# Token router of a two-layer tower: the experts of the tiles are worked out right after the counts instead of behind the one-hot rows

### What does this kernel compute?

```python
# layer 0: E = 8, one expert a token
probs = softmax(xt @ Ws + bs);  routes = argmax(probs);  prob_max = max(probs)
h = gelu(einsum('td,edf->etf', xt, W1) + b1);  y = einsum('etf,efd->etd', h, W2) + b2
out = y[route of the token] * prob_max

# layer 1: E = 4, two experts a token
logits = xm @ gate_w.T + gate_b
topv, topi = top_k(logits, 2);  gates = softmax(topv)
for e in range(4):
    he = gelu(xm @ exp_w1[e] + exp_b1[e]);  oe = he @ exp_w2[e] + exp_b2[e]
    moe_out += comb[..., e:e+1] * oe
```

### What does the change do?

In `router_dve` the three instructions that work out the tiles' experts, with their signal, move from behind the one-hot rows to right behind the running sum `TINC` that they read. The line that sets `nt` and `w` moves with them. Nothing is added and nothing is left out. The weights' transfers are issued by the sync engine, whose code is the same.

```diff
             c(v.tensor_copy(TF[:, te], TI[:, te]))
             c(v.tensor_tensor_scan(TINC[:, te], ones[:, te], TF[:, te], 0.0, ALU.mult, ALU.add))
+            nt, w = NT[l], 2 * NT[l]
+            c(v.tensor_tensor(GE[:, 0:nt, te], iota[:, 0:nt].unsqueeze(2).broadcast_to([P, nt, E]),
+                              TINC[:, te].unsqueeze(1).broadcast_to([P, nt, E]), ALU.is_ge))
+            c(v.tensor_reduce(TEF[:, 0:nt], GE[:, 0:nt, te], AX, ALU.add))
+            v.tensor_scalar(TE[:, 0:nt], TEF[:, 0:nt], float(E - 1), None, ALU.min).then_inc(sem("tile_experts"), 1)
             c(v.tensor_tensor(TB[:, te], TINC[:, te], TF[:, te], ALU.subtract))
...
             c(v.tensor_reduce(SLF[:, 0:KB], POS[:, :].rearrange("p (e b) -> p b e", e=E), AX, ALU.add))
-            nt, w = NT[l], 2 * NT[l]
...
             for n in range(KB):
                 v.tensor_scalar(OLO[:, n, :], iota[:, :], LOF[:, n:n + 1], None, ALU.is_equal).then_inc(sem("slot_onehot"), 1)
 
-            c(v.tensor_tensor(GE[:, 0:nt, te], iota[:, 0:nt].unsqueeze(2).broadcast_to([P, nt, E]),
-                              TINC[:, te].unsqueeze(1).broadcast_to([P, nt, E]), ALU.is_ge))
-            c(v.tensor_reduce(TEF[:, 0:nt], GE[:, 0:nt, te], AX, ALU.add))
-            v.tensor_scalar(TE[:, 0:nt], TEF[:, 0:nt], float(E - 1), None, ALU.min).then_inc(sem("tile_experts"), 1)
             v.wait_ge(sem("slots_placed"), 1)
```

### What does the profiler show before the change?

One profiled execution on the slowest core, in us unless ns is written; L12 is line 12 of the kernel. 1 busy time (PEld: TensorE's weight loads), 2 busy tenths in 40 slices (PEclk: granted clock), 3 DMA queues, 4 the chain that ended last, 5 costly groups with the idle time before them and its releaser, 6 DMA issues. The chain is left out here.

```text
span 1345.7 us, 22868 instructions
## 1 busy us (share of the span) xinstructions
PE 1134.2 (84%) x7544; PEld 649.1 (48%) x7544; DVE 718.3 (53%) x1270; ACT 687.5 (51%) x1351; POOL 268.7 (20%) x460
## 2 busy tenths in 40 slices
PE   3789999999974999675348999999998983799992
PEld 2453333333363888531225333333336562688882
DVE  2688888888463000165467888888861137000003
ACT  3457777777831333145035777777784221333330
POOL 4232110011002344210012311111101000344431
PEclk9999999999985999888568999999999996799997
DMA  7033222222013566402213222222201012466665
GB/s 111 6 43 37 37 36 33 31 32 36 2 47 105 170 194 198 129 0 31 34 47 48 29 34 37 36 36 36 35 3 37 0 43 70 149 190 198 182 187 164
DMA packets 63411, 96.60 MB, mean 72 GB/s; under 512 B 21220, under 2 KB 41444, under 8 KB 63092
## 3 DMA queue, kind: packets, MB, share of 16 engines
q1 hardware_dynamic: 56308, 81.90, 27.8%
q0 software_dynamic: 7040, 13.90, 3.8%
HBM read 61.98 MB, written 13.04 MB: 56 GB/s over the span
## 5 line engine op out<-in xcount | busy, mean ns | idle before, releaser
L689 DVE TENSOR_REDUCE arena<-PS 128x1 f32<-128x1024 f32 x384 | 453.3, 1214 | 63.3 <-PE PS L535 63.1
L628 ACT ACTIVATE arena<-PS 128x512 f32<-128x512 f32 x768 | 420.5, 602 | 125.6 <-PE PS L548 117.4
L548 PE MATMUL PS<-arena 99*128 99x512 bf16 x768 | 261.2, 382 | 6.5 <-ACT arena L628 3.6
L535 PE MATMUL PS<-arena 96*128 96x512 bf16 x768 | 230.9, 381 | 10.6 <-DVE arena L449 8.0
L560 PE MATMUL PS<-arena 128*32 128x256 f32 x3072 | 206.2, 385 | 0.0
L1088 DVE TENSOR_TENSOR arena<-PS,arena 128x384 f32<-128x384 f32 x34 | 19.0, 558 | 306.1 <-PE PS L1027 306.1
L548 PEld LDWEIGHTS PS<-arena 99*128 99x128 bf16 x768 | 72.2, 96 | 169.1 <-ACT arena L628 93.2
L1027 PE MATMUL PS<-arena 128*128 128x192 f32 x816 | 141.6, 330 | 1.6 <-DVE arena L1088 1.6
L1027 PEld LDWEIGHTS PS<-arena 128*128 128x128 f32 x816 | 131.7, 190 | 12.8 <-issue 12.8
L560 PEld LDWEIGHTS PS<-arena 128*32 128x32 f32 x3072 | 80.4, 109 | 111.9 <-ACT arena L628 56.6
L1065 ACT ACTIVATE arena<-PS,arena 128x256 f32<-128x256 f32 x204 | 78.0, 481 | 86.9 <-PE PS L1017 86.9
(11 more groups left out here) (172 smaller groups left out, 1033.9 us busy)
## 6 DMA issues: line engine op xcount, KB each, us to landing
arena<-in_moe_w SPq DMA_DIRECT2D x68, 576.0 KB, 4.3
arena<-arena SPq DMA_DIRECT2D x96, 96.0 KB, 2.7
arena<-arena SPq DMA_DIRECT2D x96, 64.0 KB, 2.7
arena<-yrows SPq DMA_DIRECT2D x12, 384.0 KB, 5.6
arena<-in_moe_b SPq DMA_DIRECT2D x34, 96.0 KB
arena<-arena SPq DMA_DIRECT2D x96, 32.0 KB, 2.4
arena<-arena SPq DMA_DIRECT2D x192, 1.5 KB
xrows<-arena SPq DMA_DIRECT2D x2, 1536.0 KB, 6.3
```

The source lines that it names most:

```text
L535: last = pe.matmul(PS[:, SQ_BANK[x % 2] + half, :], KQ[1][s][0:KA, qb * P:(qb + 1) * P], KQ[0][s][0:KA, half * 512:(half + 1) * 512], star ...
L548: pe.matmul(PS[:, bank, :], KQ[0][s][:, kb * P:(kb + 1) * P], KQ[1][s][:, half * 512:(half + 1) * 512], start=True, stop=True).then_inc(se ...
L628: act.activation(PR[:, x % 8, half * 512:(half + 1) * 512], PS[:, sk_slot(x, half)[0], :], ACT.Exp, scale=HD ** -0.5).then_inc(sem("k_take ...
L689: v.tensor_reduce(MX[:, s, qb:qb + 1], PS[:, SQ_BANK[x % 2]:SQ_BANK[x % 2] + 2, :].rearrange("p a b -> p (a b)"), AX, ALU.max)\
```

### How long did it take before?

| | before |
|---|---|
| median of 3 runs | 1348.4 us (1347.21 to 1349.49) |
| the profiled execution | 1347.27 us, its span 1345.7 us |
| PE busy | 1134.2 us, 84% of the span |
| DVE busy | 718.3 us, 53% |
| ACT busy | 687.5 us, 51% |
| POOL busy | 268.7 us, 20% |
| router chain on DVE, layer 0 and layer 1 | ends at 414.3 us and at 1140.0 us |
| first product of a tile (L1015), layer 0 and layer 1 | starts at 427.76 us and at 1155.26 us |

### Did it help?

Faster: a run takes 0.73% less time than it did.

The kernel after takes 1337.28 us (median of 5 runs, 1336.39 to 1341.12) against 1348.12 us before (5 runs, 1345.67 to 1349.49). The ratio is 0.9927, 95% interval 0.9912 to 0.9941, which is 8.0 to 11.9 us less. The profiled execution took 1336.39 us, its span is 1334.8 us against 1345.7 us.

What follows compares the result with a forecast made beforehand. The prediction took TensorE's wait for gathered rows, whose gathers share the DMA engines with the weights, as the bound. Gains of 5.3 to 7.7 us less 0.9 us gave 5.6 us: 1342.8 us, range 1339.8 to 1345.6 in 8 of 10 cases.

Steps and rivals of the forecast that it cites:

- What waits: Between each router's end and a tile's first product, TensorE was said to wait for gathered rows, not for weights.
- How early the weights go: Weights issued about 12 us earlier in layer 0, 15 us in layer 1, and in before the gathers start.
- What the freed gathers give: Gathers landing sooner before the first products: 3.3 to 4.5 us gained in layer 0, 2.0 to 3.2 in layer 1.
- the later tokens: The three moved instructions delay the one-hot rows, so tokens come about 0.45 us later per layer, 0.9 us in all.
- What holds back the second tile in layer 1: In layer 1 the second tile's gathers, issued 2.5 us later, may hold back some tenths of the gain.
- What the start gains reaches the end: After the start TensorE is busy without gaps, so the start's whole gain was said to shorten the kernel.
- The sum: Gains of both layers less 0.9 us: between 4.4 and 6.8 us less, taken as 5.6 us.
- The strongest way to the other side: First gathers slow by themselves (cold queue, four at once), leaving only the later tokens: 1349.3 us; no separate chance given.

### Why was the prediction wrong in size and right in mechanism?

**The main cause.** The first two tiles' weights (2.5 MB, issued by the sync engine) shared the DMA engines with the four gathers that the first products wait for. Working out the experts early lets these weights go while VectorE still builds the one-hot rows and the DMA engines are idle (share 0.00 before). The gathers of layer 0 then land in 2.6 us in the median, from 7.3 us. With the experts early but the weights held back to their old time, the kernel was at 1.0003 of the time before (0.9991 to 1.0015) against 0.9927 with them early. With the kernel before and only the weights put behind the gathers, a gather again took 2.66 us. With half of the weights held back, the four gathers of layer 0 took 5.5, 5.7, 3.9 and 3.8 us, and the first product of the layer came 2.3 us sooner than before instead of 4.8 us. So the cause is shown from three sides.

**What waits: right.** The prediction said that TensorE waits for gathered rows and not for weights. In the kernel after the two waits of layer 0 for gathers shrank from 10.25 + 2.15 us to 5.46 + 1.39 us, and in neither kernel does a product wait for weights. The first of these waits in the kernel before:

```profile
423.63 1.09 PE L1005 MATMUL PS<-ident,arena 128*128 128x128 f32 x4 [10.25 <-DMA arena<-xrows,arena]
```

**How early the weights go: enough, but by luck in layer 0.** The prediction had them go about 12 us earlier in layer 0 and 15 us in layer 1, and be in before the gathers start. Counted from the copy of the router's counts they go 8.9 us earlier in layer 0 and 14.5 us in layer 1. In layer 0 that was just enough: the DMA engines' share falls from 1.00 to 0.44 in the last 1.5 us before the first gather starts. Less room would have cost a part of the gain, as the kernel with half of the weights held back did.

**What the freed gathers give: wrong, the step that failed.** The prediction took 3.3 to 4.5 us for layer 0 and 2.0 to 3.2 us for layer 1. The traces show 7.91 - 2.65 = 5.3 us and 6.89 - 2.79 = 4.1 us on the awaited gathers. Two things were mis-sized in one subtraction. First, the profile's time to landing counts from the start of the instruction that issues the gather (in the kernel after the fourth gather starts at 419.81 us, lands in 2.5 to 2.7 us, and its rows are transposed at 422.46), and the prediction subtracted it from a wait counted from that instruction's end, 0.95 us later; that lost 0.95 us in each layer. This alone puts even the upper end of its sum, 6.8 us, at 8.7 us. Second, for the lower end and so for the middle it took the median of all gathers, 3.7 us, as the undisturbed one. But most gathers in that median run beside the weights of later tiles: the 22 of them that start between 440.8 and 528.6 us in the kernel after still take 3.7 us in the median. The least of all, 2.5 us, which the prediction used for its upper end only, was the undisturbed figure. With both mended, the rows of the kernel before give 7.9 - 2.5 = 5.4 us and 6.9 - 2.5 = 4.4 us, less 0.9 us for the later tokens: 8.9 us off 1348.4 us, or 1339.5 us. That is inside the measured interval of 8.0 to 11.9 us.

**What holds back the second tile in layer 1: right in kind, and about 0.1 us.** The prediction let the second tile's gathers keep some tenths back. The transposes of tile 1, which before waited for ScalarE's copy of tile 0, wait for their gathered rows now, and start at 1143.91 in the kernel after, 0.2 us behind the end of that copy. The awaited gather gained 4.1 us and the tokens came 0.41 us later, and the first product of the layer came 3.57 us sooner from the counts on, so about 0.1 us is kept back there. The same transposes in the kernel before:

```profile
1154.39 1.08 PE L1005 MATMUL PS<-ident,arena 128*128 128x128 f32 x4 [1.20 <-ACT arena L1055]
```

**The later tokens: right.** Forecast were 0.45 us in each layer, measured 0.42 and 0.41 us. TensorE's last product, which the three instructions used to hide, now shows as a wait of VectorE of 0.33 us.

**What the start gains reaches the end: right.** The tiles behind run at TensorE's pace in both kernels (first to last read of a result in layer 0: 117.40 us before, 117.00 us after; in layer 1: 152.46 and 151.76 us, and 151.85 us in the kernel before with its weights put behind the gathers, so a difference of this size comes without early weights too).

**The sum.** Stage by stage, from the copy of the counts to the first product of a tile in both layers, the change is worth 8.4 us. The measured ratio says 9.8 us, with 8.0 to 11.9 inside its interval; the forecast was 5.6 us, and its range ended at 1339.8 us, above the 1337.28 us measured. The profiled pair differs by 10.9 us, and no run here shows 2.5 us of that to be an effect of the change. 1.04 us are TensorE's clock at the first products of layer 0: a kernel that differs from the kernel after in layer 1 alone starts the same product at the same 423.37 us, and needed 4.75 us for twelve products where the kernel after needed 3.68 us. Its granted clock rises from half to full between 427.0 and 427.5 us, that of the kernel after between 425.0 and 425.5 us. The Trainium skill, on the page TensorE: Matmul & The Clock Gate in "What's actually happening", has the moment at which the clock rises vary from run to run of one kernel. The rows agree, as the two kernels do the same up to there. The other 1.5 us are the net of small differences in other stages and weren't traced to a cause.

The strongest way to the other side, that the first gathers are slow by themselves, is refuted by the kernel before with its weights put behind the gathers: its fourth gather took 2.66 us. Its first product then waited 4.11 us for the weights in layer 0 and 5.46 us in layer 1, so it gained nothing (1.0015 of the time before).

How the sharing is arranged inside the DMA engines no run here shows. The Trainium skill, on the page DMA: Bandwidth & Descriptors in "Queues, rings and completion order", has each DMA engine take turns between the queues it has work for, a packet at a time. The median landing of 2.6, 4.7 and 7.3 us in layer 0 with none, half and all of the weights beside the gathers agrees with that, and would agree with a shared limit at the memory as well; these two weren't told apart.

### What carries over to other kernels?

Look for a stretch in which the DMA engines are idle ahead of one in which they are crowded, and move what doesn't hang on the late result into the first: here three instructions, moved ahead of the one-hot rows at a cost of 0.4 us in each layer, let 2.5 MB go early and were worth 8.4 us net. Compare the room with the need: the 2.5 MB took about 9.6 us, and that is all that layer 0 left them before the first gather. A transfer that no engine is seen to wait for can still set the time, through the transfer beside it. When the undisturbed duration of a transfer is taken from a profile, take it from rows where nothing runs beside it and count from the same event as the wait does; a median over all of them holds the disturbance itself.

### What was not expected of the hardware?

A gather of 128 rows that lands in 2.5 to 2.8 us alone took up to 7.9 us in layer 0 with 2.5 MB of weights in flight, about three times as long, with the DMA engines' share at 0.76.

The first gather instruction of layer 1 keeps GpSimd for 4.06 us, in every trace of this case, where in layer 0 it takes 1.02 us. In layer 1 VectorE adds two large buffers in the same microseconds; in the kernel after:

```profile
1134.18 3.36 DVE L903 TENSOR_TENSOR H<-H,arena 128x3072 f32<-128x3072 f32 x1
1134.39 4.06 POOL L972 DMA_INDIRECT arena<-xrows,arena  x1 [100.04 <-DVE arena L891]
```

The Trainium skill, on the page SBUF — State Buffer in "SBUF: two separate sides", has VectorE and GpSimd share a pair of ports that one of them holds for a whole instruction, a VectorE operation with two SBUF inputs among the cases when GpSimd reads SBUF. The rows fit that, since the gather's instruction ends 0.9 us after the add, about its usual length, and in layer 0 no such add runs beside it. The cause isn't shown, as it wasn't tried with the add moved. The 3.0 us more lie on the path to the first product of layer 1: the second gather is issued 0.30 us behind that instruction, and TensorE waits for it.
